# A state-space layer with experts: the scan's sums of squares by way of GpSimd, and a chunk's states by one product of 128 rows

## The chip, the cores and the metric

One core of a Trainium2 chip. The metric is device time of one launch in microseconds (us). TensorE (PE in the profile; its weight loads are PEld) multiplies into PSUM, VectorE (DVE) and ScalarE (ACT) work between SBUF and PSUM, GpSimd (POOL) works on SBUF alone, SyncE (SP) issues DMAs. All data are float32.

## The reference, cut to what matters

Four sequences of 1024 tokens of width 256 go through a state-space layer and then through a layer of 64 experts. The change lies in the first. Its core, per head (64 heads of 8 channels, 64 states, chunks of 32 tokens):

```python
Y_diag = einsum('bclhn,bcshn,bhcls,bcshp->bclhp', C, B, L, X)      # within a chunk
states = einsum('bclhn,bhcl,bclhp->bchpn', B, decay_states, X)     # what a chunk adds to the state
new    = dec[..., None, None] * carry + states                     # from chunk to chunk
Y_off  = einsum('bclhn,bchpn,bhcl->bclhp', C, prev_states, exp(A_cum))
y = (Y_diag + Y_off + D * X) * silu(gate)                          # 512 channels a token
y = y * rsqrt(mean(y * y, -1) + EPS) * norm_weight
out = y @ out_proj_w.T                                             # 512 -> 256
```

The change concerns two of these: `states`, and the mean of the squares `y * y` over 512 channels.

## The kernel before

One program runs the stages `prepare`, `scan`, `route`, `tables`, `experts` and `combine` one after the other. `scan` walks over 32 tiles of 128 tokens. A tile holds two stretches of 64 tokens, of two sequences (`b` = 0, 1), each of two chunks (`j` = 0, 1); chunk `ch` = 2b + j has the tile's rows 32 ch to 32 ch + 31. Channels lie in four blocks of 128.

Every engine has its own written-out order of work, `tile_round`, in a loop over pairs of tiles; semaphores join them (`done(n, 2)` asks for the tile two before). In round n TensorE does, in this order: the projection of tile n+1's last three blocks (`project_xbc`, L488), the decays of its chunks 0 and 1 (`decay_sums`, L530), the output projection of tile n-1 (`project_out`, L585 and L589), the token decays of tile n (`token_sums`, L537), the decays of chunks 2 and 3 (L530), the products within chunks (`within_chunks`, L549 and L554) around the gate (`project_gate`, L497), the transposes of tile n+1 (`turn`, L505 and L508), then `states` for j = 0 (L571 reads the state, L576 makes what the two chunks add), `c_times_b` (L516), the first blocks of tile n+2, and `states` for j = 1.

`project_out` first multiplies y by the weights (four products of 256 columns). Then it waits for `y_sq` and sums the squares over channels: four products, accumulated, in which a block of squares (128 channels by 128 tokens) is the loaded operand and a column of ones the moving one. `out_done` releases `mean_square` on VectorE (L840), a power on GpSimd (`rms`, L727) and `add_input` (L847).

`states` makes for each j two products: B of a chunk (`bn`, rows 32 ch to 32 ch + 31, 64 columns) times the weighted x of the same rows (`xdec`, 512 columns). The two chunks use different rows of TensorE's array and different halves of the output `ring[j]`. `bn` is filled by `keep_b` on ScalarE, one copy of 128x64 (L660).

ScalarE's round: the exponentials of two chunks (L667), the token decays (`token_exps`, L682, into `et`), two more chunks, `conv_tanh`, `gate_tanh`, `keep_b`, `spread` (16 copies, L676, after xdt), `layer_input`, `newest_tap` (L642 and L643), and last `squares` (L692), which writes y squared into `et`, the tile's buffer that then is free. VectorE's round: `older_taps` (L741, two SBUF inputs each, six and later nine of them) around `weigh` (L802, two SBUF inputs, chunks 0 and 1, later 2 and 3), `mean_square`, `silu_conv`, `move_bc`, `add_input`, `scale_x` (L787: xdt, then xdec), `silu_gate`, `decay_state` and `add_state` (L812, L818) for both j, `scale_off` (L825), `gated_y` (L832, L835). GpSimd has only the power.

Of the kernel before, what the change touches and what calls it, by code (L numbers as in the profile page):

```python
# [43 lines left out]
def done(n, back=0):  # L44

    return n + 1 + LEAD - back
# [26 lines left out]
def prepare(nc, once, c, src, res, kept, x_tiles, cum_rows):  # L78
# [16 lines left out]
    with ExitStack() as ctx:  # L95
# [138 lines left out]
        @block.gpsimd  # L234
        def _(pool):
            def powers(g):
                q = g % 2
                pool.wait_ge(s["var"], g + 1)
                nc.gpsimd.tensor_tensor(small[:, q, 2], small[:, q, 0], c["minus_half"][:, 0:GT], ALU.pow)\
                    .then_inc(s["scale"], 1)  # L240
                pool.wait_ge(s["eps_var"], g + 1)
                nc.gpsimd.tensor_tensor(group(res["rstd"], g), small[:, q, 1], c["minus_half"][:, 0:GT], ALU.pow)\
                    .then_inc(s["rstd"], 1)

            nc.gpsimd.memset(kept["zero"][:], 0.0)
            nc.gpsimd.memset(kept["fill"][:, :, 0:H], 0.0)
            nc.gpsimd.memset(kept["fill"][:, :, H:H + TOPK], -1.0)
            nc.gpsimd.memset(kept["fill"][:, :, H + TOPK:], 0.0)
            for name in ("xw", "state", "cx", "xbd"):
                nc.gpsimd.memset(kept[name][:], 0.0)  # L250
            pool.wait_ge(s["early_loaded"], 16 * len(early))
            for g in range(NG):
                powers(g)
                if g == 2:
                    pool.wait_ge(s["late_loaded"], 16 * len(late))
                if g in (2, 3):
                    k = g - 2
                    for name in ("w_xbc", "w_gate"):
                        nc.gpsimd.tensor_scalar(c[name][:, k, :], c[name][:, k, :], c["ln_w"][:, k:k + 1], None, ALU.mult)
                if g >= 4:  # L260
                    b = g - 4
                    nc.gpsimd.tensor_scalar(c["w_out"][:, b, :], c["w_out"][:, b, :], c["norm_w"][:, b:b + 1], None, ALU.mult)
                    last = nc.gpsimd.tensor_scalar(kept["skip_diag"][:, b, :], c["ident"][:], c["skip"][:, b:b + 1], 0.5,
                                                   ALU.mult, ALU.mult)
            last.then_inc(s["weights_scaled"], 1)
# [114 lines left out]
def scan(nc, c, res, kept, x_tiles, x_rows, cum_rows):  # L380
# [6 lines left out]
             "cb_done cb_masked cum_loaded0 cum_loaded1 "  # L387
             "d0 d1 d2 d3 e0 e1 e2 e3 m0 m1 m2 m3 x_dt x_dec spread y_diag e_sum e_exp y_off0 y_off1 "
             "s0 s1 decayed0 state0 decayed1 state1 "
             "y_scaled y_both y_gated y_sq out_done ms_eps rms xl attn x_loaded0 x_loaded1 filled pool_passed")  # L390
    cum_t = cum_rows.rearrange("h (n t) -> n h t", t=TILE)
    cum_l = cum_rows.rearrange("(g h) (n c l) -> n c h g l", h=HQ, c=CT, l=CH)
    cum_s = cum_rows.rearrange("(g h) (n c l) -> n c g h l", h=HQ, c=CT, l=CH)
# [1 line left out]
    with loop_semaphores(nc, names) as s, ExitStack() as ctx:  # L395
        def sb(name, shape):
            return ctx.enter_context(nc.sbuf_tensor(name, shape, F32))
# [8 lines left out]
        gth = gate  # L406
        cx = kept["cx"]
        brep = sb("brep", [128, 2, 2, HQ, CH])
        bn = sb("bn", [128, 2, NS])
        cbm = sb("cbm", [128, 2, CT, CH])  # L410
        m = sb("m", [128, 2, CT, HG, CH])
        xdt = sb("xdt", [128, 2, CI])
# [65 lines left out]
        def _(pe):  # L478
# [82 lines left out]
            def states(n, q, j, ahead):  # L561

                if ahead > 0:
                    pe.wait_ge(s[f"e{2 + j}"], done(n + 1))
                if j == 0:
                    pe.wait_ge(s["y_scaled"], done(n, 1))
                    pe.wait_ge(s["state1"], done(n, 2))
                else:
                    pe.wait_ge(s["state0"], done(n))
                for k in range(XB):  # L570
                    last = nc.tensor.matmul(off[:, k, :, j, :], state[:, q, 128 * k:128 * k + 128],  # L571
                                            cx[:, q, j].rearrange("p a b -> p (a b)"), start=True, stop=True)
                last.then_inc(s[f"y_off{j}"], 1)
                for b in range(2):
                    ch, rows = 2 * b + j, slice(CH * (2 * b + j), CH * (2 * b + j) + CH)
                    last = nc.tensor.matmul(ring[j][NS * b:NS * b + NS, :], bn[rows, q, :], xdec[rows, q, :],  # L576
                                            start=True, stop=True)
                last.then_inc(s[f"s{j}"], 1)

            def project_out(n, q):  # L580

                pe.wait_ge(s["y_gated"], done(n))
                pe.wait_ge(s["attn"], done(n, 1))
                for b in range(XB):
                    last = nc.tensor.matmul(pc[:, 0:H], y[:, q, b * 128:(b + 1) * 128], c["w_out"][:, b, :],  # L585
                                            start=(b == 0), stop=(b == XB - 1))
                pe.wait_ge(s["y_sq"], done(n))
                for b in range(XB):
                    last = nc.tensor.matmul(pc[:, H:H + 1], ysq[:, q, b * 128:(b + 1) * 128], c["ones"][:, 0:1],  # L589
                                            start=(b == 0), stop=(b == XB - 1))  # L590
                last.then_inc(s["out_done"], 1)

            def tile_round(n, q, use, ahead=2, behind=True):

# [3 lines left out]
                if behind:  # L598
                    project_out(n - 1, 1 - q)
                token_sums(n, q)  # L600
                if ahead > 0:
                    decay_sums(n + 1, 1 - q, (2, 3), use + q)
                within_chunks(n, q, (0, 1))
# [24 lines left out]
            for n in range(NT - 3, NT):  # L628
                tile_round(n, n % 2, n // 2, ahead=min(2, NT - 1 - n))
            project_out(NT - 1, 1)  # L630

        @block.scalar
        def _(act):
# [23 lines left out]
            def keep_b(n, q):  # L657
                act.wait_ge(s["turned_bc"], done(n))
                act.wait_ge(s["s1"], done(n, 2))
                nc.scalar.activation(bn[:, q], pb[:, 0:NS], ACT.Copy).then_inc(s["b_kept"], 1)  # L660

            def chunk_exps(n, q, chunks):

# [14 lines left out]

            def token_exps(n, q):
                act.wait_ge(s["e_sum"], done(n))  # L680
                act.wait_ge(s["out_done"], done(n, 2))
                nc.scalar.activation(et[:, q], pd[:], ACT.Exp).then_inc(s["e_exp"], 1)  # L682

            def layer_input(n, q, it):
# [37 lines left out]

        @block.gpsimd
        def _(pool):
            def rms(n, q):
                pool.wait_ge(s["ms_eps"], done(n))
                nc.gpsimd.tensor_tensor(small[:, q, 1:2], small[:, q, 0:1], c["minus_half"][:, 0:1], ALU.pow)\  # L727
                    .then_inc(s["rms"], 1)

            with pool.Fori(0, NT // 2) as it:  # L730
                for q in range(2):
                    rms(2 * it + q, q)

        @block.vector
# [1080 lines left out]
def build(nc, src, dram, out):  # L1815
# [5 lines left out]
    with ExitStack() as ctx:  # L1821
# [12 lines left out]
        with ExitStack() as inner:  # L1834
# [3 lines left out]
            for name, shape in (("rstd", [128, NT]), ("nbias", [128, NT]), ("dt", [128, NT, NH]), ("dA", [128, NT, NH]),  # L1838
                                ("to_end", [128, NT, NH]), ("decay0", [128, NT, NH]), ("decay1", [128, NT, NH])):
                res[name] = inner.enter_context(nc.sbuf_tensor("r_" + name, shape, F32))  # L1840
            for name, shape in (("fill", [128, FILL // 112, ROW]), ("xw", [128, 2, NB, 2, TAPS - 1 + HALF]), ("cx", [128, 2, 2, 2, CH]),
                                ("xbd", [128, 2, CT, HG, HQ * P]), ("state", [128, 2, CI]), ("skip_diag", [128, XB, 128])):
                kept[name] = inner.enter_context(nc.sbuf_tensor(name, shape, F32))
            kept["by_end"], kept["by_begin"] = c["by_end"], c["by_begin"]
# [103 lines left out]
```

## Time and profile before

| | |
|---|---|
| median of 3 runs | 1669.63 us (1669.21 to 1671.28) |
| the profiled execution | 1668.24 us, span 1666.4 us |
| TensorE busy over the span | 1398.7 us (84%) |
| VectorE | 1089.8 us (65%) |
| ScalarE | 783.3 us (47%) |
| GpSimd | 502.0 us (30%) |
| mean granted clock of TensorE | 0.909 |

The scan's rounds run from about 150 to 700 us, 18.0 us each; before them lies `prepare`, behind them, from about 735 us, routing, experts and combination. Durations of matmuls are modelled at their end, and matmuls overlap; the time from one start to the next says more than a duration. A product in float32 appears as two MATMUL records and two weight loads. A count such as x4 merges neighbours of one line into one row, from the first start to the last end.

### The profile page before, as it was taken

The page shows a single profiled execution, that of the slowest core. Times are in us where ns is not written, and L with a number is a line of the kernel's source. Part 1 is how long each engine was busy: PE and PEld are TensorE (multiplying, and loading weights), DVE is VectorE, ACT ScalarE, POOL GpSimd, SP SyncE. Part 2 cuts the span into 40 slices and gives each one's busy share as a digit, 9 for nine tenths or more (in the row PEclk, how much of TensorE's full clock was granted, in tenths as well). Part 3 has the DMA queues.
Part 4 walks back from the last instruction along what each step waited for, and adds up shares of the span by engine and source line. Part 5 has one row for each costly group of instructions (what it writes and reads, how often), then busy time and mean ns, then how long its engine had stood idle before and what let it go on. Part 6 is the DMA issues. An engine that isn't in the chain of part 4 may idle for free. (4 is left out here: it accounts for less than half of the span.)

```text
span 1666.4 us, 43072 instructions
## 1 busy us (share of the span) xinstructions
PE 1398.7 (84%) x11690; PEld 1104.3 (66%) x11691; DVE 1089.8 (65%) x4493; ACT 783.3 (47%) x2158; POOL 502.0 (30%) x520
## 2 busy tenths in 40 slices
PE   4748999999999999936867760399999999999797
PEld 3626777777777777634445440388888888888686
DVE  3325888888888888847788882266666666666022
ACT  3535767767767767612422310155554454555011
POOL 6200000000000000013577776444444444444000
PEclk8677999999999999967978885699999999999899
DMA  4213334334334334311232332455565555664685
GB/s 148 87 23 106 108 111 148 109 108 151 110 108 136 125 107 132 129 41 54 86 126 101 109 110 82 149 183 182 178 183 182 181 180 176 186 184 143 222 303 194
DMA packets 126310, 228.33 MB, mean 137 GB/s; under 512 B 38194, under 2 KB 83892, under 8 KB 126132
## 3 DMA queue, kind: packets, MB, share of 16 engines
q1 hardware_dynamic: 69488, 132.92, 25.0%
q0 software_dynamic: 20352, 57.37, 9.4%
q10 hardware_dynamic: 36420, 37.44, 8.0%
q8 instruction: 23, 0.38, 0.1%
q14 instruction: 27, 0.22, 0.0%
HBM read 102.21 MB, written 125.44 MB: 137 GB/s over the span
## 5 line engine op out<-in xcount | busy, mean ns | idle before, releaser
L1547 POOL DMA_INDIRECT y_rows<-p_y,p_to x228 | 218.1, 957 | 260.2 <-ACT p_y L1706 145.5
L1597 PE MATMUL p_y<-p_w,p_hT 88*128 x912 | 234.7, 379 | 0.0
L727 POOL TENSOR_TENSOR small<-small,c_minus_half 128x1 f32<-128x1 f32 x32 | 31.3, 979 | 633.3 <-DVE small L840 633.3
L1341 POOL DMA_INDIRECT x_rows<-row,scatter_to x192 | 188.7, 983 | 99.9 <-issue 56.5
L1680 ACT ACTIVATE p_th<-p_h 128x176 f32<-128x176 f32 x230 | 72.9, 317 | 299.4 <-DVE p_picked L1634 189.6
L1579 PE MATMUL p_h<-p_w,p_xT 128*128 x920 | 190.2, 330 | 10.5 <-issue 4.3
L676 ACT ACTIVATE xbd<-xdt 32x128 f32<-32x128 f32 x512 | 157.1, 307 | 39.5 <-DVE xdt L787 33.9
L741 DVE SCALAR_TENSOR_TENSOR acc<-xw,c_conv_w,acc 128x128 f32<-128x128 f32 x480 | 142.9, 348 | 33.6 <-ACT acc L643 29.1
L1650 DVE SCALAR_TENSOR_TENSOR p_h<-p_th,p_h 128x176 f32<-128x176 f32 x230 | 77.7, 338 | 131.3 <-ACT p_th L1680 130.8
L1597 PEld LDWEIGHTS p_y<-p_w,p_hT 88*128 88x128 f32 x912 | 154.9, 190 | 12.4
L1579 PEld LDWEIGHTS p_h<-p_w,p_xT 128*128 128x128 f32 x920 | 138.2, 190 | 35.9 <-issue 29.5
L1626 DVE COPY p_xT<-p_turn 128x256 f32<-128x256 f32 x231 | 98.1, 425 | 40.1 <-issue 19.2
L1567 PE MATMUL p_turn<-c_ident,p_xe 128*128 128x128 f32 x462 | 89.4, 275 | 39.7 <-DMA p_xe<-x_rows 39.7
L1706 ACT ACTIVATE p_y<-p_y,p_weight 128x256 f32<-128x256 f32 x228 | 107.8, 473 | 9.4 <-PE p_y L1597 3.8
L1567 PEld LDWEIGHTS p_turn<-c_ident,p_xe 128*128 128x128 f32 x462 | 66.1, 143 | 62.8 <-DMA p_xe<-x_rows 39.9
L1753 PE MATMUL p_total<-p_y,c_ident 128*128 128x256 f32 x384 | 90.4, 386 | 0.0
L1589 PE MATMUL p_ht<-c_ident,p_h 128*88 128x128 f32 x458 | 87.7, 273 | 0.0
L530 PE MATMUL ring<-c_by_end,c_by_begin 52*128 52x512 f32 x256 | 78.2, 651 | 8.6 <-DMA c_by_begin<-cum_rows 4.6
L1685 ACT ACTIVATE p_hT<-p_ht 88x256 f32<-88x256 f32 x229 | 85.0, 371 | 0.1
L802 DVE TENSOR_TENSOR m<-m,cbm 128x512 f32<-128x512 f32 x128 | 82.4, 685 | 1.4 <-issue 0.3
L1753 PEld LDWEIGHTS p_total<-p_y,c_ident 128*128 128x128 f32 x384 | 74.7, 195 | 10.7
L667 ACT ACTIVATE m<-ring 128x512 f32<-128x512 f32 x128 | 71.3, 628 | 12.5 <-PE ring L530 12.5
(250 smaller groups left out, 2846.5 us busy)
## 6 DMA issues: line engine op xcount, KB each, us to landing
x_rows<-fill SPq DMA_DIRECT2D x128, 479.5 KB, 5.2
p_xe<-x_rows ACTq DMA_DIRECT2D x234, 137.0 KB
p_y<-y_rows SPq DMA_DIRECT2D x32, 768.0 KB, 5.3
p_w<-in_w SPq DMA_DIRECT2D x128, 176.0 KB
p_x<-in_x SPq DMA_DIRECT2D x16, 512.0 KB, 3.7
xin<-in_x SPq DMA_DIRECT2D x32, 128.0 KB, 2.1
out<-p_res ACTq DMA_DIRECT2D x8, 512.0 KB, 3.2
y_rows<-p_y,p_to POOLq DMA_INDIRECT x228
```

What stands on the lines that cost most here:

```text
L676: last = nc.scalar.activation(xbd[CH * h:CH * h + CH, q, ch, :, P * h:P * h + P], src, ACT.Copy)
L741: last = nc.vector.scalar_tensor_tensor(acc[:, b], xw[:, q, b, :, k:k + HALF], c["conv_w"][:, b, k:k + 1], acc[:, b], ALU.mult, ALU.add)
L1341: nc.gpsimd.indirect_dma_start(tok["x_rows"], bass.IndirectOffsetOnAxis(ap=tok["scatter_to"][:, r, t, k:k + 1], axis=0), tok["row"][:, r, ...
L1547: pool.indirect_dma_start(y_rows, bass.IndirectOffsetOnAxis(ap=to[:, q], axis=0), ys[:, q], None)\
L1567: last = nc.tensor.transpose(ps_x[q % 2][:, k * TILE:(k + 1) * TILE], xe[:, q, k * 128:(k + 1) * 128], c["ident"][:])
L1579: last = nc.tensor.matmul(ps_h[q % 2][:, 0:EI], xT[:, q % 2, k * TILE:(k + 1) * TILE], w1[:, bass.ds(buffer, 1), k * EI:(k + 1) * EI].rear ...
L1589: last = nc.tensor.transpose(ps_t[q % 2][0:EK, k * TILE:(k + 1) * TILE], hh[:, q % 2, k * EK:(k + 1) * EK], c["ident"][:])
L1597: last = nc.tensor.matmul(ps_y[q % 2][:, 0:H], hT[:, q % 2, k * TILE:(k + 1) * TILE], w2[:, bass.ds(buffer, 1), k * H:(k + 1) * H].rearran ...
L1626: nc.vector.tensor_copy(xT[:, q % 2], ps_x[q % 2][:, 0:KH * TILE]).then_inc(s["xT"], 1)
L1685: nc.scalar.activation(hT[:, q % 2], ps_t[q % 2][0:EK, 0:2 * TILE], ACT.Copy).then_inc(s["hT"], 1)
L1706: nc.scalar.activation(ys[:, q], ps_y[q % 2][:, 0:H], ACT.Identity, scale=weight[:, q]).then_inc(s["y_kept"], 1)
L1753: last = nc.tensor.matmul(total[g % 4][:, t], c["ident"][:], yg[:, n % WIDE, k, :], start=False, stop=(k == TOPK - 1))
```

## The change

Two edits. First, the squares: GpSimd adds the four blocks of squares, in two steps (256 columns, then 128), into `ysum`; TensorE then makes one product with ones in place of four. That product is taken out of `project_out` and stands in a function of its own, `square_sums`, called after `token_sums`. `et` is released by `y_sum` and no longer by `out_done`. Second, the states: `bn` gets a place for each (j, b) and zeros elsewhere, so that one product of 128 rows gives both chunks of a j; the rows of the other chunks meet zeros. `keep_b` fills it by four copies of 32x64. The zeros are written once, in `prepare`.

```diff
-            for name in ("xw", "state", "cx", "xbd"):
+            for name in ("xw", "state", "cx", "xbd", "bn"):
                 nc.gpsimd.memset(kept[name][:], 0.0)
...
-        bn = sb("bn", [128, 2, NS])
+        bn = kept["bn"]
+        half_sum = sb("half_sum", [128, 2 * TILE])
+        ysum = sb("ysum", [128, 2, TILE])
...
-                for b in range(2):
-                    ch, rows = 2 * b + j, slice(CH * (2 * b + j), CH * (2 * b + j) + CH)
-                    last = nc.tensor.matmul(ring[j][NS * b:NS * b + NS, :], bn[rows, q, :], xdec[rows, q, :],
-                                            start=True, stop=True)
+                last = nc.tensor.matmul(ring[j][:], bn[:, q, j, :], xdec[:, q, :], start=True, stop=True)
                 last.then_inc(s[f"s{j}"], 1)
...
-                pe.wait_ge(s["y_sq"], done(n))
-                for b in range(XB):
-                    last = nc.tensor.matmul(pc[:, H:H + 1], ysq[:, q, b * 128:(b + 1) * 128], c["ones"][:, 0:1],
-                                            start=(b == 0), stop=(b == XB - 1))
-                last.then_inc(s["out_done"], 1)
+
+            def square_sums(n, q):
+
+                pe.wait_ge(s["y_sum"], done(n))
+                nc.tensor.matmul(pc[:, H:H + 1], ysum[:, q], c["ones"][:, 0:1], start=True, stop=True).then_inc(s["out_done"], 1)
...
                 if behind:
                     project_out(n - 1, 1 - q)
                 token_sums(n, q)
+                if behind:
+                    square_sums(n - 1, 1 - q)
                 if ahead > 0:
                     decay_sums(n + 1, 1 - q, (2, 3), use + q)
...
-                nc.scalar.activation(bn[:, q], pb[:, 0:NS], ACT.Copy).then_inc(s["b_kept"], 1)
+                for ch in range(CT):
+                    rows, b, j = slice(CH * ch, CH * ch + CH), ch // 2, ch % 2
+                    last = nc.scalar.activation(bn[rows, q, j, NS * b:NS * b + NS], pb[rows, 0:NS], ACT.Copy)
+                last.then_inc(s["b_kept"], 1)
...
-                act.wait_ge(s["out_done"], done(n, 2))
+                act.wait_ge(s["y_sum"], done(n, 2))
                 nc.scalar.activation(et[:, q], pd[:], ACT.Exp).then_inc(s["e_exp"], 1)
...
+            def square_half_sums(n, q):
+
+                pool.wait_ge(s["y_sq"], done(n))
+                nc.gpsimd.tensor_tensor(half_sum[:], ysq[:, q, 0:2 * TILE], ysq[:, q, 2 * TILE:], ALU.add).then_inc(s["y_half"], 1)
+                pool.wait_ge(s["y_half"], done(n))
+                pool.wait_ge(s["out_done"], done(n, 2))
+                nc.gpsimd.tensor_tensor(ysum[:, q], half_sum[:, 0:TILE], half_sum[:, TILE:], ALU.add).then_inc(s["y_sum"], 1)
...
                 for q in range(2):
+                    square_half_sums(2 * it + q, q)
                     rms(2 * it + q, q)
```

## Rows read from the trace of the kernel before

**Rows 1.** Busy time of each engine in one round of the scan; PEclk is the granted clock

```profile
600.00:618.00 18.00, 17.87 (x239) 13.76 (x238) 15.78 (x39) 12.70 (x37) 1.09 (x1) 1.00 0.39 122
```

**Rows 2.** TensorE in order of time: start, duration, engine, line, operation, output<-inputs, form, count

```profile
608.94 1.07 PE L576 MATMUL ring<-xdec,bn 32*64 32x512 f32 x4
609.95 0.66 PE L516 MATMUL bank_bc<-cx,brep 128*128 128x64 f32 x4
...
611.68 1.08 PE L571 MATMUL bank_off<-cx,state 128*128 128x64 f32 x8
...
615.23 1.13 PE L530 MATMUL ring<-c_by_end,c_by_begin 52*128 52x512 f32 x4
616.29 1.99 PE L585 MATMUL bank_out<-c_w_out,y 128*128 128x256 f32 x8
618.12 0.95 PE L589 MATMUL bank_out<-c_ones,et 128*128 128x1 f32 x8
619.00 1.04 PE L537 MATMUL bank_x<-cum,c_spread 64*128 64x128 f32 x7
...
620.94 1.16 PE L549 MATMUL bank_diag<-cv,skip_diag 128*128 128x128 f32 x8
```

**Rows 3.** ScalarE in order of time, same round; brackets: idle time before, and releaser

```profile
609.06 5.09 ACT L676 ACTIVATE xbd<-xdt 32x128 f32<-32x128 f32 x16 [1.06 <-DVE xdt L787]
...
617.17 0.69 ACT L692 ACTIVATE et<-y 128x512 f32<-128x512 f32 x1
```

**Rows 4.** VectorE in order of time, same round, with the next xdt

```profile
608.33 0.69 DVE L787 TENSOR_TENSOR xdt<-bank_x,r_dt 128x512 f32<-128x512 f32 x1 [0.65 <-PE bank_x L508]
...
610.85 0.69 DVE L818 TENSOR_TENSOR state<-state,ring 128x512 f32<-128x512 f32 x1
...
615.40 0.69 DVE L835 SCALAR_TENSOR_TENSOR y<-y,gate 128x512 f32<-128x512 f32 x1
...
617.84 1.29 DVE L802 TENSOR_TENSOR m<-m,cbm 128x512 f32<-128x512 f32 x2
619.04 2.70 DVE L741 SCALAR_TENSOR_TENSOR acc<-xw,c_conv_w,acc 128x128 f32<-128x128 f32 x9
...
626.34 0.69 DVE L787 TENSOR_TENSOR xdt<-bank_x,r_dt 128x512 f32<-128x512 f32 x1 [0.84 <-PE bank_x L508]
```

**Rows 5.** GpSimd's groups by line: count, busy us, mean ns of one, idle before

```profile
L262 POOL TENSOR_SCALAR c_w_out<-c_w_out,c_norm_w 128x256 f32<-128x256 f32 x4 | 3.7, 930 | 0.0
...
L263 POOL TENSOR_SCALAR skip_diag<-c_ident,c_skip 128x128 f32<-128x128 f32 x4 | 1.5, 374 | 0.0
```

**Rows 6.** VectorE and GpSimd in order of time, in two rounds and at the scan's end

```profile
604.10 1.29 DVE L802 TENSOR_TENSOR m<-m,cbm 128x512 f32<-128x512 f32 x2
604.11 1.09 POOL L727 TENSOR_TENSOR small<-small,c_minus_half 128x1 f32<-128x1 f32 x1 [17.09 <-DVE small L840]
...
621.93 1.28 DVE L802 TENSOR_TENSOR m<-m,cbm 128x512 f32<-128x512 f32 x2
622.10 0.93 POOL L727 TENSOR_TENSOR small<-small,c_minus_half 128x1 f32<-128x1 f32 x1 [16.90 <-DVE small L840]
...
727.27 0.55 POOL L727 TENSOR_TENSOR small<-small,c_minus_half 128x1 f32<-128x1 f32 x1 [15.09 <-DVE small L840]
```

**Rows 7.** GpSimd and VectorE in order of time, in the preparation

```profile
25.36 1.55 POOL L259 TENSOR_SCALAR c_w_gate<-c_w_gate,c_ln_w 128x512 f32<-128x512 f32 x1
25.55 0.51 DVE L167 SCALAR_TENSOR_TENSOR p_small<-p_mv,p_small 128x4 f32<-128x4 f32 x1
25.98 0.15 DVE L170 SCALAR_TENSOR_TENSOR r_nbias<-p_mv,r_rstd 128x4 f32<-128x4 f32 x1
```

**Rows 8.** Two stretches near the scan's end, and TensorE in the last tile

```profile
700.10:703.30 3.20, 2.12 (x16) 1.53 (x16) 2.02 (x5) 3.08 (x11) 0.00 (x0) 1.00 0.00 0
703.50:706.70 3.20, 1.02 (x3) 0.50 (x2) 3.17 (x7) 1.78 (x5) 0.00 (x0) 0.50 0.00 0
...
725.29 1.71 PE L589 MATMUL bank_out<-c_ones,et 128*128 128x1 f32 x8
```

More of the change, by code:

```diff
@@ L389, in scan @@
              "s0 s1 decayed0 state0 decayed1 state1 "
-             "y_scaled y_both y_gated y_sq out_done ms_eps rms xl attn x_loaded0 x_loaded1 filled pool_passed")
+             "y_scaled y_both y_gated y_sq y_half y_sum out_done ms_eps rms xl attn x_loaded0 x_loaded1 filled pool_passed")
     cum_t = cum_rows.rearrange("h (n t) -> n h t", t=TILE)
@@ L630, in _ @@
             project_out(NT - 1, 1)
+            square_sums(NT - 1, 1)
         @block.scalar
@@ L1840, in build @@
                 res[name] = inner.enter_context(nc.sbuf_tensor("r_" + name, shape, F32))
-            for name, shape in (("fill", [128, FILL // 112, ROW]), ("xw", [128, 2, NB, 2, TAPS - 1 + HALF]), ("cx", [128, 2, 2, 2, CH]),
+            for name, shape in (("fill", [128, FILL // 112, ROW]), ("xw", [128, 2, NB, 2, TAPS - 1 + HALF]), ("cx", [128, 2, 2, 2, CH]), ("bn", [128, 2, 2, 2 * NS]),
                                 ("xbd", [128, 2, CT, HG, HQ * P]), ("state", [128, 2, CI]), ("skip_diag", [128, XB, 128])):
```

## The prediction, as recorded before the result was known

> **What bounds the kernel now.** I read first the busy time of each engine in a stretch of 18.00 us, one round of the scan [rows 1]. TensorE is busy for 17.87 of 18.00 us at the full clock, VectorE for 15.78, ScalarE for 12.70, GpSimd for 1.09. So TensorE sets the round, and the change takes work from it. But VectorE has only some 2 us to spare, so I followed one round in order of time, engine by engine [rows 2 to 4], to see what lies just behind TensorE. I call the start of xdt (608.33) zero; the next one comes at 626.34, a round of 18.01. The reader is to see three things there. ScalarE starts spreading x at 0.73 (0.04 after xdt ends) and runs without a break to the squares, which end at 617.17 + 0.69, that is at 9.53 [rows 3, 4]. TensorE starts within_chunks (L549) at 12.61, and from there to the next xdt it takes 5.40 [rows 2, 4], with no idle time of TensorE in between in the view. And VectorE starts the weighing of chunks 0 and 1 (L802, two inputs in SBUF) at 9.51, in the same instant as the squares end, and goes on with nine conv taps, also two inputs in SBUF, to 13.41 [rows 4].
>
> **What the change takes from TensorE.** The squares' four products (L589) take 0.88 from their start to that of L537 [rows 2]; one product is two records of 0.11 each. It stands now between token_sums and the second decay_sums, which overlapped before (1.94 from L537 to L549), so some overlap is lost: I take 0.98 to 1.08 for token_sums and the step behind it, 0.40 for the new product (0.22, and an estimate of 0.18 for two changes of the rows in use), and 1.06 for decay_sums, as L530 to L585 shows [rows 2]. From the end of project_out to L549 that is 2.6 against 2.82: 0.2 saved. The states' products (L576) take 1.01 to the start of L516; they already run as concurrent pairs. One product of 128 rows and 512 columns is two records, each twice one of L585's 256 columns (1.83 for 8, so 0.43 to 0.46): 0.1 to 0.3 saved, twice a round [rows 2]. In all TensorE needs 17.2 to 17.6 us a round. The Trainium skill says in "TensorEngine Tiling (Array Packing)", Key Properties, that a change of tiling mode drains the array; that agrees with L576 taking 1.01 where 0.86 to 0.92 would stream, and none of my sums needs it.
>
> **What it adds off TensorE.** keep_b becomes four ScalarE operations of 32 rows. At the pace of L676 (16 in 5.09, 0.32 each) that is up to 0.96 more. ScalarE waits 1.06 for xdt right behind keep_b [rows 3], which covers it, and c_times_b (L516, at 1.62) comes later than its end at about 0.63 [rows 2]. Without that cover the spread, and all that follows, would start later by what is missing. The new zeros and semaphores lie ahead of the loop: nothing. rms stands behind the half sums in GpSimd's queue, but its input comes from the product that waits for them: nothing. Earlier release of et by y_sum: nothing, it is two rounds old.
>
> **The chain that decides.** TensorE now waits in order for y_sum, and behind that wait stand decay_sums, within_chunks, the gate, turn, and so the next xdt. y_sum comes from squares through two adds on GpSimd that depend on each other. The trace has no add on GpSimd; the nearest rows are a scaling of 128x256 at 0.93 and of 128x128 at 0.37 [rows 5]. I take 0.80 and 0.45 (with two inputs to read, the second is not as cheap as 0.37), bounds 0.55 to 1.10 and 0.30 to 0.70. By the Trainium skill, "GPSIMD Engine Reference", Performance versus the Vector engine, an add with two inputs takes about 2.6 cycles of 1.2 GHz an element; the estimate by it is 0.56 and 0.28 before fixed costs, and a round some 0.3 shorter than the one below. No run here shows it.
>
> Now what GpSimd does beside VectorE. Its power of one column (L727) takes 0.55 with VectorE idle (727.27). In the loop it takes 1.09 or 0.93, and each time it ends 0.41 after the end of the L802 instruction that runs: 604.10 + 0.69 = 604.79 against 605.20, and 621.93 + 0.69 = 622.62 against 623.03 [rows 6]. These are two of the 30 powers that fall on an L802; the other two of the 32 have VectorE idle. So a GpSimd operation waits for the end of a VectorE instruction with two SBUF inputs, and 0.14 of its own time (0.55 less 0.41) is hidden in the wait. The opposite way the rows are thin: L167 took 0.51 under a GpSimd scaling, L170 0.15 under the same one [rows 7]. For the instruction of VectorE that stands behind an add I bound the delay by 0 and by the add's 0.66; I take 0.66, because the add reads to its end as L802 does. The Trainium skill, "SBUF — State Buffer", Who interferes with whom, states that a VectorE instruction with two SBUF inputs and a GpSimd instruction that reads SBUF block one another for whole instructions; with GpSimd waiting the trace agrees (0.41 after the end), with VectorE waiting L170 speaks against it.
>
> Step by step: squares end 9.53, first add asked for at about 9.6, while the first L802 runs from 9.51 to 10.20. The add goes on to 10.20 + 0.66 = 10.86. The second L802, held till then, ends at 11.55; the second add is ready by about 11.0, waits for it and ends at 11.55 + 0.31 = 11.86. With 0.10 to TensorE (0.04 and 0.14 are such steps [rows 2 to 4]) the product starts at 11.96, L549 at 11.96 + 0.40 + 1.06 = 13.42, the next xdt at 18.82. The round is longer by 0.81. VectorE loses 1.0 to 1.1 in it, which it has, as it waited 0.65 for xdt and the round grew. Thirty rounds: +24.3. At the end of the scan four cold products of the squares become one: L589 took 1.71 in the last tile [rows 8], where VectorE is idle and the adds end beside project_out; for that and the tile before it I take -2.0, an estimate. Sum: 1668.24 + 22.3 = 1690.5 in the profiled execution's own time; the median of the runs shown is 1.39 above it, so **1692**. With the bounds: no delay of VectorE and the short second wait give 18.34 (1677), the short adds 18.42 (1680), the long ones 19.37 (1708).
>
> **Rivals.** (a) GpSimd isn't held, as with the two powers outside the weighing. Then y_sum comes at 9.6 + 0.80 + 0.45 and a step of 0.1, the product at 11.0, the round is 17.9; with short adds another chain binds: xdt to the second off product 3.35 (it starts 0.14 after add_state ends), from there to project_out 4.55 (y ends at 616.09), 4.44 to L549 (1.83 and a step of 0.07 to token_sums, 1.08, 0.40, 1.06), 5.40 to xdt, together 17.74 [rows 2, 4]. Thirty times -0.13 to -0.27, and -2.0: 1660 to 1664. For it: L170; against: the 30 powers. Chance 0.15. (b) The wait is paid once, and the second add slips in: 18.15 to 18.35, 1672 to 1678. Chance 0.13. (c) The clock. TensorE would stand idle for about 1.1 us ahead of the product in each round. From 700.10 to 703.30 it was busy for 2.12 of 3.20, so idle for 1.08; the granted clock was 1.00 in that stretch (2.4 GHz) and 0.50 (1.2 GHz) in the next [rows 8], though TensorE had little to do there. If half of the rounds lost one stretch of 3.4 us so, each by up to 1.7, that is 25 more: 1717. For it: that row; against: TensorE has more work in every other stretch of this round. Chance 0.12. (d) VectorE keeps its turn until the taps end at 13.41: the round is over 21, 1760 or more. The powers got in between two L802, so 0.03. (e) All lands on the old round: two adds of together 0.9 us and half of the waits, 18.0 to 18.1, 1667 to 1670. Chance 0.05. The forecast has 0.52.
>
> **How the numbers follow.** About 0.2% (3.3 us) is what can be told from no change. Faster 0.14 (a), same 0.08 (e and the edge of b), slower 0.78. The range 1670 to 1716 holds the forecast with its bounds, b, and most of c; a, d and c's end are left out, some 0.2.
>
> **What would show it.** Right: rounds of 18.4 to 19.4 between two xdt; an idle time of about 1 us on TensorE ahead of the new product that ends with the second add; the adds lasting longer than their work, each ending a fixed time after an L802 or L741; a gap or a longer instruction in the weighing; L576's two records in about 0.9. Wrong: adds that end within 1.4 us of the squares, with TensorE dense and a round under 18; or L549 late for another reason, such as the spread starting late behind keep_b, or records at twice the length.

## The result, and the profile after

The changed kernel takes 1691.43 us (median of 4 runs, 1683.19 to 1695.86), the kernel before 1669.89 us on the same chip: ratio 1.0121, 95% interval 1.009 to 1.0152, so slower by 1.2%. Its profiled execution took 1693.15 us, its span is 1691.3 us; the span before was 1666.4 us.

The 24.9 us between the spans lie here. From the first to the last of the 30 rounds (xdt of tile 1 to xdt of tile 31) the loop took 564.79 us, before 540.14: +24.65. Ahead of it xdt of tile 1 came 3.5 earlier (154.7 against 158.2), from the last xdt of the loop to the start of `route` it took 39.3 against 36.3, and the rest is 0.7 longer. A round is 18.44 to 18.45 us in 21 of the 30, 18.56 in one, and 19.83 to 19.90 in eight; before it was 17.99 to 18.02 in all. So the loop's loss has two parts: 30 x 0.44 = 13.3, and 8 x 1.41 = 11.3.

Busy time over the whole span, from the page of after: TensorE has 5 us less than before, VectorE, ScalarE and GpSimd 23, 26 and 54 more.

```profile
PE 1393.3 (82%) x11370; PEld 1102.7 (65%) x11371; DVE 1112.4 (66%) x4493; ACT 809.2 (48%) x2254; POOL 556.1 (33%) x585
```

One round of after in order of time (start, duration, engine, line, operation, output<-inputs, form, count; in brackets the idle time ahead and what ended it). TensorE, ScalarE, VectorE, GpSimd; the last two rows are GpSimd in the last tile:

```profile
606.50 1.08 PE L576 MATMUL ring<-xdec,bn 128*128 128x512 f32 x2
607.42 0.55 PE L518 MATMUL bank_bc<-cx,brep 128*128 128x64 f32 x4
...
613.88 1.99 PE L584 MATMUL bank_out<-c_w_out,y 128*128 128x256 f32 x8 [0.16 <-DVE y L849]
615.80 1.16 PE L539 MATMUL bank_x<-cum,c_spread 64*128 64x128 f32 x8
617.68 0.38 PE L590 MATMUL bank_out<-c_ones,ysum 128*128 128x1 f32 x2 [0.73 <-POOL ysum L736]
617.99 1.13 PE L532 MATMUL ring<-c_by_end,c_by_begin 52*128 52x512 f32 x4
619.05 2.08 PE L551 MATMUL bank_diag<-cv,skip_diag 128*128 128x128 f32 x8
...
606.71 5.08 ACT L681 ACTIVATE xbd<-xdt 32x128 f32<-32x128 f32 x16 [0.39 <-DVE xdt L801]
...
614.96 0.70 ACT L697 ACTIVATE et<-y 128x512 f32<-128x512 f32 x1
...
605.98 0.69 DVE L801 TENSOR_TENSOR xdt<-bank_x,r_dt 128x512 f32<-128x512 f32 x1 [0.55 <-PE bank_x L510]
...
615.49 1.82 DVE L816 TENSOR_TENSOR m<-m,cbm 128x512 f32<-128x512 f32 x2
617.24 2.89 DVE L755 SCALAR_TENSOR_TENSOR acc<-xw,c_conv_w,acc 128x128 f32<-128x128 f32 x9
...
625.83 0.69 DVE L801 TENSOR_TENSOR xdt<-bank_x,r_dt 128x512 f32<-128x512 f32 x1 [1.86 <-PE bank_x L510]
...
615.73 1.03 POOL L733 TENSOR_TENSOR half_sum<-et 128x256 f32<-128x256 f32 x1 [12.77 <-ACT et L697]
616.92 0.71 POOL L736 TENSOR_TENSOR ysum<-half_sum 128x128 f32<-128x128 f32 x1 [0.16 <-POOL half_sum L733]
...
747.67 0.72 POOL L733 TENSOR_TENSOR half_sum<-et 128x256 f32<-128x256 f32 x1 [13.74 <-ACT et L697]
748.55 0.46 POOL L736 TENSOR_TENSOR ysum<-half_sum 128x128 f32<-128x128 f32 x1 [0.16 <-POOL half_sum L733]
```

The reader is to see three things. TensorE stands still for 0.73 ahead of the product with ones (L590), until the second sum is there (0.72 to 0.80 over the 30 rounds, 0.76 in the mean); before, nothing stood still there [rows 2]. The weighing of two chunks (L816) takes 1.82 where it took 1.29 [rows 4], and the nine taps behind it (L755) 2.89 where they took 2.70. And the adds take 1.03 and 0.71 beside VectorE, 0.72 and 0.46 without it. As the waits of TensorE from 195 to 695 us add up (us in total, times, longest):

```profile
PE bank_out L590 <- POOL ysum L736: 20.6, 27, 0.8
PE bank_off L573 <- DVE state L832: 4.5, 27, 0.2
PE bank_out L584 <- DVE y L849: 2.0, 13, 0.2
```

This is also one of the eight long rounds. Busy time of the engines in stretches of it (start:end, length, busy us and count of PE, PEld, DVE, ACT, POOL, then the granted clock, DMA share, GB/s):

```profile
615.70:619.00 3.30, 2.57 (x15) 1.56 (x14) 3.27 (x8) 1.53 (x3) 1.74 (x2) 1.00 0.05 12
619.10:622.40 3.30, 3.30 (x75) 3.01 (x74) 3.23 (x9) 1.71 (x3) 1.00 (x1) 0.50 0.08 12
...
600.00:618.00 18.00, 16.90 (x228) 13.09 (x225) 15.99 (x38) 13.46 (x39) 2.67 (x3) 1.00 0.38 122
```

In the stretch with the wait TensorE is idle for 0.73 at a clock of 1.00 (2.4 GHz), and the next stretch, in which it is busy throughout, is granted 0.50 (1.2 GHz). L551, the first operation in it, takes 2.08 for its eight records instead of 1.16, and from its start to the next xdt (625.83) it is 6.78 where a round at the full clock has 5.38.

### The profile page after: what moved, and what is told of

Its sections match the earlier page's. It is cut to its first block and busy times, and to the rows that moved or that the text cites. A ratio compares the mean times of both kernels' runs of the same rounds, so it can differ in the third digit from the quotient of the medians.

```text
span 1691.3 us, 42629 instructions
## 1 busy us (share of the span) xinstructions
PE 1393.3 (82%) x11370; PEld 1102.7 (65%) x11371; DVE 1112.4 (66%) x4493; ACT 809.2 (48%) x2254; POOL 556.1 (33%) x585
## 3 DMA queue, kind: packets, MB, share of 16 engines
q1 hardware_dynamic: 69488, 132.92, 24.9%
## 5 line engine op out<-in xcount | busy, mean ns | idle before, releaser
L733 POOL TENSOR_TENSOR half_sum<-et 128x256 f32<-128x256 f32 x32 | 32.5, 1016 | 505.8 <-ACT et L697 505.8
L755 DVE SCALAR_TENSOR_TENSOR acc<-xw,c_conv_w,acc 128x128 f32<-128x128 f32 x480 | 148.6, 359 | 33.7 <-ACT acc L645 29.2
L1640 DVE COPY p_xT<-p_turn 128x256 f32<-128x256 f32 x231 | 98.2, 425 | 35.1 <-issue 17.9
L1720 ACT ACTIVATE p_y<-p_y,p_weight 128x256 f32<-128x256 f32 x228 | 108.1, 474 | 17.8 <-PE p_y L1611 12.0
L816 DVE TENSOR_TENSOR m<-m,cbm 128x512 f32<-128x512 f32 x128 | 98.5, 811 | 0.0
L532 PE MATMUL ring<-c_by_end,c_by_begin 52*128 52x512 f32 x256 | 74.6, 660 | 8.8 <-DMA c_by_begin<-cum_rows 4.5
```

The lines of the kernel that those rows point to most:

```text
L755: last = nc.vector.scalar_tensor_tensor(acc[:, b], xw[:, q, b, :, k:k + HALF], c["conv_w"][:, b, k:k + 1], acc[:, b], ALU.mult, ALU.add)
L816: nc.vector.tensor_tensor(m[:, q, ch], m[:, q, ch], cbm[:, q, ch][:, None, :].to_broadcast([128, HG, CH]), ALU.mult)\
L1640: nc.vector.tensor_copy(xT[:, q % 2], ps_x[q % 2][:, 0:KH * TILE]).then_inc(s["xT"], 1)
L1720: nc.scalar.activation(ys[:, q], ps_y[q % 2][:, 0:H], ACT.Identity, scale=weight[:, q]).then_inc(s["y_kept"], 1)
```

## The experiments

Rounds are the times from one xdt to the next in the profiled execution (middle value, or the mean where they alternate); "low" counts those of the 30 that met the lower clock. Ratios are to runs of the kernel before on the same chip (medians of 1669.89 to 1671.58 us).

| kernel | round | low | median us (range, runs) | ratio to before, 95% interval |
|---|---|---|---|---|
| before | 18.00 | 0 | 1669.89 (1669.21 to 1671.28, 4) | |
| after | 18.45 | 8 | 1691.43 (1683.19 to 1695.86, 4) | 1.0121 (1.009 to 1.0152) |
| after, again | 18.45 | 7 | 1693.17 (1687.26 to 1696.24, 4) | 1.0135 (1.012 to 1.0151) |
| states alone | 18.03 | 0 | 1670.04 (1664.96 to 1672.54, 10) | 0.9992 (0.998 to 1.0003) |
| squares alone | 18.44 | 2 | 1684.92 (1683.37 to 1686.47, 4) | 1.008 (1.0063 to 1.0097) |
| weighing with one SBUF input | 17.99 | 0 | 1664.48 (1 run) | |
| product later | 17.85 | 0 | 1662.73 (1661.22 to 1667.77, 4) | 0.9947 (0.993 to 0.9964) |
| one add | 17.99 | 0 | 1663.88 (1661.95 to 1665.26, 4) | 0.9952 (0.9936 to 0.9967) |
| adds that TensorE doesn't read | 18.04 | 0 | 1667.38 (1665.51 to 1669.22, 10) | 0.9978 (0.9969 to 0.9987) |
| one add, product later | 17.73 | 0 | 1658.86 (1654.86 to 1660.24, 5) | 0.9918 (0.9903 to 0.9932) |
| the same, again | 17.73 | 0 | 1656.02 (1655.37 to 1658.43, 4) | 0.9916 (0.9899 to 0.9933) |
| one add, product later, old states | 17.72 | 0 | 1666.06 (1659.58 to 1669.58, 11) | 0.9961 (0.9949 to 0.9974) |
| the same, again | 17.72 | 0 | 1666.19 (1662.38 to 1667.8, 7) | 0.9964 (0.9952 to 0.9975) |

**States alone.** The kernel before with the second edit only (`bn` and `keep_b` change with the lines shown).

```diff
-                for b in range(2):
-                    ch, rows = 2 * b + j, slice(CH * (2 * b + j), CH * (2 * b + j) + CH)
-                    last = nc.tensor.matmul(ring[j][NS * b:NS * b + NS, :], bn[rows, q, :], xdec[rows, q, :],
-                                            start=True, stop=True)
+                last = nc.tensor.matmul(ring[j][:], bn[:, q, j, :], xdec[:, q, :], start=True, stop=True)
```

> The kernel before with the second edit alone: one product of 128 rows for the states of a j, keep_b in four copies; the four products of the squares stay in project_out. Theory (the chain through VectorE stands behind TensorE): the states' block becomes 0.09 to 0.18 us shorter, twice a round, but the second off product waits for add_state (3.36 after xdt) and project_out for gated_y (4.54 later), so only some 0.05 us a round is gained: rounds of 17.95, 1666 to 1669 us. Rival (TensorE's own work sets the round): all of 0.2 to 0.5 us a round is gained, 1654 to 1663. Rival (keep_b's 0.68 us more on ScalarE delays the spread): over 1675.

No difference: 0.9992, rounds of 18.02 to 18.05, in place of 17.95; the rival falls. The round in order of time, TensorE, ScalarE and VectorE:

```profile
608.21 1.08 PE L574 MATMUL ring<-xdec,bn 128*128 128x512 f32 x2
609.12 0.55 PE L516 MATMUL bank_bc<-cx,brep 128*128 128x64 f32 x4
...
615.51 1.99 PE L582 MATMUL bank_out<-c_w_out,y 128*128 128x256 f32 x8
617.41 1.05 PE L586 MATMUL bank_out<-c_ones,et 128*128 128x1 f32 x8
618.39 1.04 PE L537 MATMUL bank_x<-cum,c_spread 64*128 64x128 f32 x7
...
613.53 0.60 ACT L687 ACTIVATE xl<-xin,r_nbias,r_rstd 128x256 f32<-128x256 f32 x1
614.15 0.28 ACT L639 ACTIVATE xw<-bank_xbc 128x128 f32<-128x128 f32 x1
...
616.66 0.69 ACT L692 ACTIVATE et<-y 128x512 f32<-128x512 f32 x1
...
607.69 0.69 DVE L787 TENSOR_TENSOR xdt<-bank_x,r_dt 128x512 f32<-128x512 f32 x1 [0.68 <-PE bank_x L508]
```

The product takes 0.91 to L516's start (1.01 before), and from xdt to project_out it is 7.82 where it was 7.96: 0.14 gained. But the squares end at 616.66 + 0.69 - 607.69 = 9.66 instead of 9.53, and their first product starts at 9.72, in step with them and no longer with TensorE's own work, and takes 0.98 to L537 instead of 0.88. The gain is gone there. So one more step than I had seen waited just behind TensorE: the squares. That they end 0.13 later comes from one place: from layer_input to squares ScalarE takes 3.13, where the kernel before had 3.00, and 0.11 of that lies ahead of the first operation of newest_tap (L639, 0.62 behind the start of layer_input where it was 0.51). In the middle of the rounds it starts 6.45 to 6.46 after xdt in all nine profiles with the states edit and 6.33 to 6.34 in the four without. So the edit brings it; by which mechanism is open.

**Squares alone.** The changed kernel with the states as before (`bn` and `keep_b` too).

```diff
-                last = nc.tensor.matmul(ring[j][:], bn[:, q, j, :], xdec[:, q, :], start=True, stop=True)
+                for b in range(2):
+                    ch, rows = 2 * b + j, slice(CH * (2 * b + j), CH * (2 * b + j) + CH)
+                    last = nc.tensor.matmul(ring[j][NS * b:NS * b + NS, :], bn[rows, q, :], xdec[rows, q, :],
+                                            start=True, stop=True)
```

> The changed kernel with the second edit taken back: two products of 32 rows for the states, one copy in keep_b; the squares go over GpSimd and one product. Theory: the whole loss comes from here. TensorE waits for y_sum, which comes 11.65 us after xdt; rounds of 18.44 as in the changed kernel where the clock stays at full speed, and some of 19.85 where it falls; 1682 to 1694 us. Rival (the states' product or keep_b has a part in the loss): clearly less than the changed kernel's 1691, under 1678.

1.008, rounds of 18.44: the loss of each round at the full clock is the squares edit's. Only two rounds met the lower clock instead of eight. In order of time, TensorE and VectorE:

```profile
616.07 0.38 PE L593 MATMUL bank_out<-c_ones,ysum 128*128 128x1 f32 x2 [0.66 <-POOL ysum L736]
...
604.37 0.69 DVE L801 TENSOR_TENSOR xdt<-bank_x,r_dt 128x512 f32<-128x512 f32 x1 [0.55 <-PE bank_x L510]
```

The product comes at 11.70, as in the changed kernel, although the squares end 0.13 earlier (9.53): the first add ends a fixed time after the first weighing instruction, which ends at 10.20 in both. The idle time ahead of the product is 0.66 instead of 0.76, as TensorE, with the slower states' products, comes to it 0.10 later.

**Weighing with one SBUF input.** In the changed kernel the weighing of chunks 0 and 1 reads a PSUM bank in place of `cbm`, so the values of `m` are not those of the reference; the work stays.

```diff
+                    other = ph[:].rearrange("p (a b) -> p a b", a=HG) if ch < 2 and not (isinstance(n, int) and n == 0) else ...
-                    nc.vector.tensor_tensor(m[:, q, ch], m[:, q, ch],
-                                            cbm[:, q, ch][:, None, :].to_broadcast([128, HG, CH]), ALU.mult)\
+                    nc.vector.tensor_tensor(m[:, q, ch], m[:, q, ch], other, ALU.mult)\
```

> The changed kernel, but the weighing of chunks 0 and 1 reads its second factor from the PSUM bank of the off products in place of the masked products of B and C in SBUF, so it has one SBUF input. This leaves that part of the computation out (the values are others, so later stages may route other numbers of tokens; only the scan's rounds are to be read). Theory (engines hold each other off where both read SBUF): the first add starts at once and takes its own 0.72 in place of 1.03, the two weighing instructions take 1.29 together in place of 1.82, y_sum comes 11.1 to 11.4 us after xdt in place of 11.65, and the round is 17.9 to 18.2 in place of 18.45. Rival (the adds are that slow beside any busy engine): 1.03 and 0.71, round 18.45. Rival for VectorE (it isn't GpSimd that lengthens the second weighing instruction): it stays at 1.22.

TensorE, GpSimd and VectorE in order of time:

```profile
617.91 0.38 PE L590 MATMUL bank_out<-c_ones,ysum 128*128 128x1 f32 x2 [0.25 <-POOL ysum L736]
...
616.52 0.73 POOL L733 TENSOR_TENSOR half_sum<-et 128x256 f32<-128x256 f32 x1 [12.80 <-ACT et L697]
617.40 0.46 POOL L736 TENSOR_TENSOR ysum<-half_sum 128x128 f32<-128x128 f32 x1 [0.16 <-POOL half_sum L733]
...
616.27 1.28 DVE L817 TENSOR_TENSOR m<-m,bank_off 128x512 f32<-128x512 f32 x2
```

Now the adds take what they take with VectorE idle (0.73 and 0.46, against 0.72 and 0.46 in the last tile), and the weighing 1.28. So it is the two inputs in SBUF that hold the two engines against each other, and the holding lengthens the chain to the product by 0.55 (11.15 from xdt, 606.76, against 11.70). The round falls by 0.46 to 17.99, within the 17.9 to 18.2 expected.

**Product later.** The changed kernel with `square_sums` behind the second `decay_sums`.

```diff
                 token_sums(n, q)
-                if behind:
-                    square_sums(n - 1, 1 - q)
                 if ahead > 0:
                     decay_sums(n + 1, 1 - q, (2, 3), use + q)
+                if behind:
+                    square_sums(n - 1, 1 - q)
```

> The changed kernel with one call moved: the product of the summed squares stands behind the second decay_sums in TensorE's order, not ahead of it. Theory (TensorE's wait in order for y_sum costs the time, 0.73 to 0.79 us idle a round): TensorE comes to it at about 11.8 us after xdt, later than y_sum at 11.65, so it no longer waits, the clock stays at full speed, and what is left is VectorE, which GpSimd holds up by 0.73 us a round: its own need is 17.95 us; rounds of 17.9 to 18.0, 1663 to 1670 us. Rival (the cost is contention alone, wherever the product stands): rounds of 18.4, 1680 or more.

0.9947: one line moved makes the loss a gain. The adds are as long as in the changed kernel and VectorE is held as long. In order of time:

```profile
613.42 1.13 PE L532 MATMUL ring<-c_by_end,c_by_begin 52*128 52x512 f32 x4
614.48 0.38 PE L590 MATMUL bank_out<-c_ones,ysum 128*128 128x1 f32 x2
614.72 1.14 PE L551 MATMUL bank_diag<-cv,skip_diag 128*128 128x128 f32 x8
...
612.38 1.02 POOL L733 TENSOR_TENSOR half_sum<-et 128x256 f32<-128x256 f32 x1 [12.13 <-ACT et L697]
613.56 0.71 POOL L736 TENSOR_TENSOR ysum<-half_sum 128x128 f32<-128x128 f32 x1 [0.16 <-POOL half_sum L733]
...
602.64 0.68 DVE L801 TENSOR_TENSOR xdt<-bank_x,r_dt 128x512 f32<-128x512 f32 x1
```

The product comes at 11.84, a little later than in the changed kernel (11.70), but the decays (1.06) now run while the sums are made, so L551 starts at 12.08 instead of 13.07. No round met the lower clock. And xdt has no idle time ahead of it any more: VectorE has become the late one.

**One add.** GpSimd makes only the first sum (`half_sum` gets a copy for each of two tiles), and TensorE adds its two halves by two products, in the place that the change gave to the one.

```diff
-                nc.tensor.matmul(pc[:, H:H + 1], ysum[:, q], c["ones"][:, 0:1], start=True, stop=True).then_inc(s["out_done"], 1)
+                for b in range(2):
+                    last = nc.tensor.matmul(pc[:, H:H + 1], half_sum[:, q, b * TILE:(b + 1) * TILE], c["ones"][:, 0:1],
+                                            start=(b == 0), stop=(b == 1))
+                last.then_inc(s["out_done"], 1)
...
-                nc.gpsimd.tensor_tensor(ysum[:, q], half_sum[:, 0:TILE], half_sum[:, TILE:], ALU.add).then_inc(s["y_sum"], 1)
```

> Edit: GpSimd makes only the first sum (256 columns, kept in two copies) and TensorE adds the two halves as two products with the ones, in the place where the changed kernel has its one product. Theory (the changed kernel's round is set by the chain squares, first sum, second sum, product, L555 on ScalarE, next L801): the second sum and its hand-over, 0.71 + 0.14 + its wait, leave the chain. The first sum ends at 10.78, TensorE goes on at 10.85 to 10.9 and has the result 0.2 later, L551 ends at about 12.5 and the round is 12.5 + 5.4 = 17.8 to 17.95; TensorE idles 0.1 to 0.2 a round ahead of the products and its clock stays at full rate: 1661 to 1667 us. Rival (the loss is the two engines holding each other off, not the length of the chain): the first sum and the two held weighings stay as they are, so most of the loss stays, rounds 18.2 to 18.4 and 1676 to 1684 us.

("L555 on ScalarE" in that text is a slip; the step meant is within_chunks, which is on TensorE, L550 and L555 in this run.) 1663.88, 0.9952, rounds of 17.94 to 18.04 (the last two 17.80). In order of time:

```profile
616.29 0.61 PE L590 MATMUL bank_out<-c_ones,half_sum 128*128 128x1 f32 x4
...
617.89 1.16 PE L550 MATMUL bank_diag<-cv,skip_diag 128*128 128x128 f32 x8
...
615.28 0.95 POOL L736 TENSOR_TENSOR half_sum<-et 128x256 f32<-128x256 f32 x1 [12.42 <-ACT et L699]
...
605.46 0.69 DVE L801 TENSOR_TENSOR xdt<-bank_x,r_dt 128x512 f32<-128x512 f32 x1
```

The products start at 10.83 and L550 at 12.43, as the theory had it, but the round is 17.99 and not 17.8 to 17.95. From L550 to the next xdt it takes 5.53 where the changed kernel had 5.38, and 0.15 of that lies in the products within chunks 2 and 3 (L555): 0.84 to the next line in place of 0.69. What they wait for is open. VectorE, too, is close behind: it waits for TensorE ahead of xdt 14 times from 200 to 680 us, 3.6 us in all, where before it was 26 times and 19.3. The rival (18.2 to 18.4) falls.

**Adds that TensorE doesn't read.** The changed kernel with the four products of the kernel before in `project_out`; the adds run, and only the release of `et` waits for them.

```diff
+                pe.wait_ge(s["y_sq"], done(n))
+                for b in range(XB):
+                    last = nc.tensor.matmul(pc[:, H:H + 1], ysq[:, q, b * 128:(b + 1) * 128], c["ones"][:, 0:1],
+                                            start=(b == 0), stop=(b == XB - 1))
+                last.then_inc(s["out_done"], 1)
...
-                if behind:
-                    square_sums(n - 1, 1 - q)
```

> Edit: the adds on GpSimd stay where the changed kernel has them, but nobody reads their sum on TensorE: the four products with the ones stand in project_out as before the change. The states edit stays. So the two engines hold each other off as in the changed kernel, and only the path from the sum to the product is gone. Theory (holding off costs VectorE 0.7 a round, which VectorE's idle time of 0.7 to 0.8 at L801 mostly covers; the loss of the changed kernel is TensorE's wait for the sum): rounds of 17.95 to 18.1, no rounds at low clock beyond before's, 1666 to 1672 us. Rival (holding off is on the chain by itself, since the square root, the taps and next L801 follow on VectorE): rounds 18.3 to 18.5 and 1678 to 1686 us.

Rounds of 18.02 to 18.06, 0.9978: the same round as with the states alone (18.03), although the engines hold each other off as in the changed kernel (adds of 1.03 and 0.70). Holding VectorE for 0.7 a round costs nothing by itself; it uses up the time that VectorE waited for xdt. That wait, from 200 to 680 us, was 19.3 us in 26 rounds before and is here

```profile
DVE xdt L799 <- PE bank_x L510: 1.3, 8, 0.2
```

So the changed kernel's loss at the full clock is TensorE's wait for the sum, and in it the contention costs only by lengthening that wait (by 0.55, as the weighing with one SBUF input showed).

**One add, product later.** Both edits shown above, together.

> Edit: as the run with one add, and the two products stand behind the second decay_sums instead of ahead of it. Theory: the sum is there when TensorE comes to it, so TensorE does not idle there at all, and L551 comes as in the run with the later place, some 0.1 to 0.3 ahead of it, because only one add stands ahead: rounds 17.6 to 17.85, 1658 to 1663 us. Rival (the round is then bounded by VectorE's own work with its held weighings, not by the sum): rounds 17.8 to 17.9 as in the run with the later place, 1661 to 1665 us.

The best of all: 0.9918, 12 us under the kernel before as it ran beside it (1671.03). Rounds of 17.65 and 17.80 by turns, 17.73 in the mean. In order of time, TensorE and VectorE:

```profile
615.02 0.61 PE L590 MATMUL bank_out<-c_ones,half_sum 128*128 128x1 f32 x4
615.49 1.14 PE L550 MATMUL bank_diag<-cv,skip_diag 128*128 128x128 f32 x8
...
602.79 0.48 DVE L861 SCALAR_TENSOR_TENSOR tokT<-bank_out,small,xl 128x256 f32 x1
603.19 0.68 DVE L801 TENSOR_TENSOR xdt<-bank_x,r_dt 128x512 f32<-128x512 f32 x1
```

VectorE goes from one to the other without a pause; only its wait for the second off product (1.15) is left in the list of its waits. So the theory's range holds and the rival's mechanism too: the bound is now the way through VectorE, its own work and that one wait, and with one hold in place of two the round is 0.12 shorter than in the run with the product later.

**After, again.** Unaltered.

> The changed kernel unaltered, to see how many of its 30 rounds fall to the lower clock in another execution. Theory (rounds of 18.45 at full clock, each round at half clock 1.4 longer, and their number differs from one execution to the next): time follows 1682 + 1.4 times that number, between 1682 and 1697 us. Rival (the 8 rounds of the first execution are fixed by the data and the place in the loop): the same 8 rounds again, 1693 us within 1 us.

Seven rounds met the lower clock, three of them the same as in the first profile of after and four others, so they are not fixed and the rival falls. But the theory's formula missed too: the profiled execution took 1687.26 and not 1682 + 7 x 1.4 = 1691.8: the low rounds explain 1.35 of the 5.9 us to the first profile, and 7.3 lie between the last xdt of the loop and `route` (32.0 against 39.3), with 2.8 the other way elsewhere. Between these two executions the difference is made behind the loop more than in it.

**One add, product later, old states.** What is the states edit worth there?

> Edit: as the run with one add and its two products behind the second decay_sums, but the states' products and keep_b are those of the kernel before. It asks what the states edit is worth once the squares are no longer the step that TensorE waits for. Theory (the states edit shortens the way from xdt to project_out by 0.14, 7.96 to 7.82, and in the run of the states edit alone the wait for the squares took that back; here nothing waits for them): without it project_out starts at 7.96 again and the round is 17.73 + 0.14, 17.8 to 17.9, 1661 to 1664 us. Rival (the states edit is worth nothing anywhere): rounds of 17.73 as with it, 1657 to 1660 us.

Rounds of 17.64 and 17.80, the same as with the 128-row product: nothing in the loop, since VectorE sets it. Yet the median is 7 us higher than with it, which neither theory had. To see whether that is chance, both ran once more, unaltered:

> The run with one add and its products behind the second decay_sums, unaltered, once more beside the next run. The two differ in the states edit alone; their rounds were equal (17.73), yet their medians stood 7 us apart, and in their profiles the difference lay between the last xdt of the loop and the start of route (30.9 against 38.2 us), where the clock of one of them was low for longer. Theory (that stretch goes by where the low clock happens to fall, whatever the states' products): the two medians come together, within 3 us. Rival (the 128-row product makes the last tiles or the clock there better): again about 1659 us here, 6 to 8 us under the run with the old states.

> The same with the old states' products, unaltered, once more beside the run before. Theory: 1659 to 1664 us, within 3 us of the run with the 128-row product. Rival: about 1666 us again, and again some 7 us more between the last xdt of the loop and the start of route.

1656.02 against 1666.19, with no overlap of the two ranges: it is not chance, the theory falls. In the two pairs of profiled executions 7.2 us each time lie behind the loop (31.0 and 32.4 against 38.2 and 39.6); the second pair has 5.5 more behind the start of `route`. From the last xdt of the loop to `route` (columns as above), first the 128-row product, then the old states:

```profile
689.20:721.60 32.40, 17.61 (x210) 13.10 (x209) 14.72 (x27) 8.15 (x23) 3.21 (x4) 0.88 0.01 2
```

```profile
688.90:728.50 39.60, 25.61 (x219) 17.87 (x217) 14.93 (x27) 7.85 (x21) 3.21 (x4) 0.64 0.00 1
```

With the old states TensorE works at a mean clock of 0.64 in the last tiles instead of 0.88 and is busy 8 us longer with nearly the same work. The length of this stretch follows the clock in all thirteen profiles: 31.0 us with 4.1 of them at the lower clock, 41.3 with 37.5, the others between, and the changed kernel itself had 39.3 with 30.5 in one execution and 32.0 with 8.4 in the next. That the states edit causes the clock there is not shown: among the other kernels with it this stretch took from 31.7 (states alone) to 41.3 us (product later).

## Why the prediction was right, and where it was not

The time came out at 1691.4 for 1692, and the wait is the one that was named. But two terms of 11 us were wrong, and they cancel. That the forecast came within 1 us is luck; the four runs of the changed kernel alone lie 12.7 us apart.

- **The size of the waits** was the first. The forecast had rounds of 18.82; at the full clock they are 18.45. The steps, from xdt: squares end 9.68 (9.53 in the forecast); first add ends 10.78 (10.86), 0.59 after the end of the first L816 at 616.18, so 0.13 of its 0.72 is hidden, as worked out from the power. The step that failed is "The second L802, held till then, ends at 11.55": the second L816 took 1.22 instead of 0.68, was held for 0.54 and not 0.66, and ended at 11.33, only 0.55 after the add. The second add ended at 11.65 (11.86), 0.32 after it (0.31). The product started at 11.70 (11.96) and took 0.31 to L532 (0.40), then 1.06 as taken; L551 at 13.07 (13.42), and 5.38 to xdt (5.40). Of the 0.37 a round, 0.14 is thus the hold, 0.08 the first add (0.72 alone, taken at 0.80; the second was right, 0.46 for 0.45), 0.09 the product, 0.05 the step to TensorE. Thirty rounds at 0.37 less are 11 us. The bound with short adds (18.42) lies near by chance, as its adds were 0.55 and 0.30. The estimate by the Trainium skill, "GPSIMD Engine Reference", Performance versus the Vector engine, was 0.56 and 0.28 before fixed costs; by the rows 0.16 and 0.18 come on top.
- **The clock** was the second. Rival (c) had a chance of 0.12 and stood outside the sum. It came in 8 of 30 rounds, not in half, at 1.41 each: 11.3 us. That the row of before showed a fall after 1.08 of idle time made the case; here it fell after 0.72 to 0.80, and in most rounds with as much it did not.
- **VectorE held by GpSimd** was the choice with thin rows, 0 to 0.66, and L170 spoke against it. It is held: 0.54 in the weighing and 0.19 in the taps, 0.7 a round instead of 1.0 to 1.1. The Trainium skill, "SBUF — State Buffer", Who interferes with whom, states that VectorE with at most one SBUF input, outside its two-port modes, does not contend with GpSimd, and with two it contends with a GpSimd instruction that reads SBUF; the run with one SBUF input agrees on both sides (adds of 0.73 and 0.46 against 1.03 and 0.71, weighing of 1.28 against 1.82). Why L170 ran on unheld is open.
- **The two ends of the scan**: xdt of tile 1 came 3.5 earlier, a term that the forecast did not have; the changed kernel run again had 155.9, the best version 159.7 and 157.0, so this differs between executions of one kernel. At the end -2.0 was taken, +3.0 came. The four products of the last tile did become one (L589 took 1.71), but the stretch lay at the lower clock for 30.5 us instead of 21.0, and the term left out what the clock does there.
- **What TensorE saves** is right: L576 takes 0.92 to the next line (1.01), TensorE's busy time in 18.00 falls from 17.87 to 16.90, a round at the full clock less its waits (20.6 + 4.5 + 2.0 us over 27 rounds, 1.00 each) is 17.45 (17.2 to 17.6 forecast), and with four products turned into two behind the decays the loop gains. It was worth nothing where the changed kernel had put the product. Not seen was that the states edit alone gains nothing, as the squares come next.
- **keep_b** hides as worked out: ScalarE still waits 0.39 for xdt, where it waited 1.06 [rows 3]. With the states edit the squares end 0.13 to 0.15 later all the same, from ahead of newest_tap, as the run with the states alone shows; that term stood at nothing, and it cost the changed kernel nothing, as the first add waited for the weighing.
- **Rivals.** (a) 17.74 is the round that the best version reached, by another way: there the sum is off TensorE's path. (b), (d) and (e) did not come.

## What to carry to other kernels

Work that is moved to an idle engine is paid by its latency on the path back: ask where the first instruction stands that waits for the result, and put work that needs nothing of it ahead (one line moved turned 1.2% slower into 0.5% faster). Then shorten the new chain before the old engine's work: one add and two products beat two adds and one product. And check a total by its terms, round by round: here a forecast within 1 us held two errors of 11 us, and two smaller ones of 5 and 3.5.

## What was not expected of the hardware

- VectorE waits for GpSimd as well as the other way: an instruction of 0.68 took 1.22 behind an add that needs 0.72 alone; each add hid 0.13 to 0.14 in the end of the VectorE instruction ahead of it (0.59 of 0.72, 0.32 of 0.46).
- TensorE's clock fell to 0.50 for a stretch in only some of the rounds with the same idle time: 8 and 7 of 30 with 0.72 to 0.80, 2 of 30 with 0.66, none with 0.17 to 0.30 (the run of the weighing with one SBUF input). What tells the rounds apart is open.
- The stretch behind the loop took from 31.0 to 41.3 us in these profiles, by and large the longer, the more of it was at the lower clock (from 4.1 to 37.5 us); two kernels with equal rounds differed by 7 and 10 us through the time outside the loop.
